# The residual of stage 1 added in PSUM by identity matmuls, in a three-stage perceiver layer

### Which function is being tuned?

```python
x = x + matmul(fake_quant(layernorm(x)), fake_quant(ctx))    # stage 1: ctx 2048 x 2048 for each row block
x = x + layernorm(x) @ (weight * block_mask).T               # stage 2: 2048 x 2048
h = layernorm(x)                                             # stage 3
x = x + (silu(h @ gate.T) * (h @ up.T)) @ down.T             # 7168 hidden, ternary weights with scales
# fake_quant(v, s, z) = (clip(round(v / s + z), 0, 255) - z) * s
```

### Which lines change?

x, divided by `s12` in place, is added to stage 1's sums by identity matmuls in the middle of each block's tiles. The statistics and the norms read the banks, with `s12` squared in the variance, and ScalarE copies the banks, times `s12`, to X. Some mask sums, ctx tiles and square roots change places. In the second half of stage 3's last product, one product (A22 times B21) is made in two halves of 256 columns in two banks.

```diff
+            def add_x(b):
+                pe.wait_ge(x_scaled, b + 1)
+                for j in range(NB):
+                    nc.tensor.matmul(bank[4 * b + j][:, :], ident[:, :], X[:, b, j * BANK:(j + 1) * BANK],
+                                     start=False, stop=False)
+            def between0():
                 pe.wait_ge(q_ready, 2)
                 transposes(1, 4)
+                add_x(0)
+            def between1():
+                transposes(0, 0, 0)
+                add_x(1)
...
-            stage1(0, transpose_q1)
+            stage1(0, between0)
-            stage1(1, lambda: transposes(0, 0, 0))
+            stage1(1, between1)
...
+            pe.wait_ge(x1_copied[0], NB)
             for j in range(NB):
                 nc.tensor.matmul(bank[j][:, :], ident[:, :], X[:, 0, j * BANK:(j + 1) * BANK],
...
+            def down4_in_halves(d):
...
+                for m in range(2):
+                    for t in range(4):
+                        for h in range(2):
+                            lo = t * BANK + m * BANK // 2
+                            last = nc.tensor.matmul(m4_bank(m)[:, m * BANK // 2:(m + 1) * BANK // 2],
+                                                    hid[g][:, A22, t0 + t, h, :],
+                                                    down_block(d, B21)[:, lo:lo + BANK // 2],
...
+                    if j == STEPS - 1:
+                        last.then_inc(m4_half, 1)
...
-                down_product(d, 6, A22, B21, m4_done)
+                if d < STEPS:
+                    down_product(d, 6, A22, B21, m4_done)
+                else:
+                    down4_in_halves(d)
...
-            context(*range(14, 24))
+            def x1_copies(b):
+                for j in range(NB):
+                    if b == 0:
+                        act.wait_ge(x1_read, j + 1)
+                    else:
+                        act.wait_ge(*((sum_done, 4 + j) if j < NB - 1 else (conv_used, 2 * KT)))
+                    nc.scalar.activation(X[:, b, j * BANK:(j + 1) * BANK], bank[4 * b + j][:, :], ACT.Identity,
+                                         bias=0.0, scale=s12).then_inc(x1_copied[b], 1)
+            context(*range(14, 23))
+            x1_copies(0)
             root(2, 0)
+            context(23)
             context(*range(24, 28))
...
             mask_sum(0, 0, 0)
+            x1_copies(1)
             mask_sum(1, 0, 1)
-            mask_sum(2, 0, 2)
             root(3, 1)
             act.wait_ge(shift_ready, 1)
             for j in range(NB // 2, NB):
-                nc.scalar.activation(L[:, 1, j * BANK:(j + 1) * BANK], X[:, 1, j * BANK:(j + 1) * BANK],
+                nc.scalar.activation(L[:, 1, j * BANK:(j + 1) * BANK], bank[4 + j][:, :],
                                      ACT.Identity, bias=shift, scale=rstd[1]).then_inc(act_norm_ready, 1)
+            mask_sum(2, 0, 2)
             fp32_copies(12, 1)
...
-            for k in range(2, 4):
-                mask_sum(k + 1, (k + 1) // 4, (k + 1) % 4)
-                weights_high(k, k % 4, True)
+            weights_high(2, 2, True)
+            mask_sum(3, 0, 3)
+            weights_high(3, 3, True)
+            mask_sum(4, 1, 0)
             x_high(8, SPLIT.stop)
...
+            def scaled_x(b):
+                vec.tensor_scalar(X[:, b, :], X[:, b, :], r12, None, ALU.mult).then_inc(x_scaled, 1)
...
-            context(6, 7, 8)
+            context(6, 7)
+            scaled_x(0)
+            context(8)
...
-            context(*range(14, 19))
-            residual(1, 0, s12, ALU.mult, (conv_used, KT),
-                     between={1: lambda: context(19), 3: lambda: context(20), NB: lambda: context(21)})
-            inverse_root(2, 0, 1.0)
+            context(14, 15)
+            scaled_x(1)
+            context(16, 17, 18)
             for j in range(NB):
-                normalised(0, slice(j * BANK, (j + 1) * BANK)).then_inc(norm_ready, 1)
+                dve.wait_ge(*((sum_done, 1 + j) if j < NB - 1 else (conv_used, KT)))
+                last = vec.bn_stats(stats[:, 0, 6 * j:6 * j + 6], bank[j][:, :]).then_inc(x1_read, 1)
                 if j % 2:
-                    context(22 + j // 2)
-            context(24, 25, 26)
+                    context(19 + j // 2)
+            dve.wait_ge(x1_read, NB)
+            scaled_variance(0)
+            context(21, 22)
+            inverse_root(2, 0, s12)
+            for j in range(NB):
+                normalised_bank(0, j, x1_copied[0])
+                if j % 2:
+                    context(23 + j // 2)
+            context(25, 26)
...
             mask_weights_0(0, 1, 2, 3)
-            residual(4, 1, s12, ALU.mult, (conv_used, 2 * KT))
-            normalise_half(3, 1, 1.0)
+            for j in range(NB):
+                dve.wait_ge(x1_copied[1], j + 1)
+                last = vec.bn_stats(stats[:, 1, 6 * j:6 * j + 6], bank[4 + j][:, :])
+            then(last)
+            scaled_variance(1)
+            normalise_half(3, 1, s12, copied=x1_copied[1])
...
-            dve.wait_ge(m4_done, done(QUADS + len(DOWN) - 1))
             for m in range(2):
                 part = slice(m * BANK // 2, (m + 1) * BANK // 2)
-                vec.tensor_tensor(c21_out[:, part], down_bank(1, 6)[:, part],
+                dve.wait_ge(m4_half, m + 1)
+                vec.tensor_tensor(c21_out[:, part], m4_bank(m)[:, part],
                                   down_scale[:, low1 + part.start:low1 + part.stop], ALU.mult).then_inc(c_scaled, 1)
-            for m in range(2):
-                part = slice(m * BANK // 2, (m + 1) * BANK // 2)
                 add_out(9 + m, 1, c21_out[:, part], low1 + part.start, BANK // 2)
```

More of the change, by code:

```diff
@@ L142, in perceiver_layer @@
         correction = [col(37 + b) for b in range(B)]
+        r12, s12_sq, s12_half = col(40), col(41), col(42)
         bank = [es.enter_context(nc.psum_tensor(f"bank{n}", [P, BANK], F32)) for n in range(8)]
@@ L183, in perceiver_layer @@
         weight_used = sem("weight_used")
+        x_scaled = sem("x_scaled")
+        x1_read = sem("x1_read")
+        x1_copied = [sem(f"x1_copied{b}") for b in range(B)]
         x2_copied = sem("x2_copied")
@@ L206, in perceiver_layer @@
         m4_done = sem("m4_done")
+        m4_half = sem("m4_half")
         c11_part = sem("c11_part")
@@ L249, in down_bank, with m4_bank @@
             return bank[(7 * u + pos) % 8]
+        def m4_bank(m):
+            return down_bank(1, 6) if m == 0 else down_bank(0, 6)
         def done(n):
@@ L479, in stage1 @@
                             last.then_inc(sum_done, 1)
-            def transpose_q1():
+            def add_x(b):
[4 more added lines that the diff above has]
+            def between0():
                 pe.wait_ge(q_ready, 2)
                 transposes(1, 4)
+                add_x(0)
+            def between1():
+                transposes(0, 0, 0)
+                add_x(1)
             pe.wait_ge(q_ready, 1)
@@ L640, in down_product @@
                 last.then_inc(signal, 1)
+            def down4_in_halves(d):
+                u, j = DOWN[d]
+                g, t0 = j // 2, 4 * (j % 2)
+                if j == 0:
+                    pe.wait_ge(down_step, 7)
+                for m in range(2):
[5 more added lines that the diff above has]
+                                                    down_block(d, B21)[:, lo:lo + BANK // 2],
+                                                    start=j == 0 and t == 0 and h == 0,
+                                                    stop=j == STEPS - 1 and t == 3 and h == 1, skip_group_check=True)
+                    if j == STEPS - 1:
+                        last.then_inc(m4_half, 1)
+                if j < STEPS - 1:
+                    last.then_inc(m4_done, 1)
             def down1(d):
@@ L931, in more_constants @@
             def more_constants():
-                vec.tensor_tensor(s12, s1, s2, ALU.mult)
+                then(vec.tensor_tensor(s12, s1, s2, ALU.mult))
+                vec.reciprocal(r12, s12)
+                then(vec.tensor_tensor(s12_sq, s12, s12, ALU.mult))
+                vec.tensor_scalar(s12_half, s12_sq, -0.5, None, ALU.mult)
                 then(vec.tensor_scalar(zc2, z2, 0.0, QMAX, ALU.max, ALU.min))
@@ L945, in variance, with scaled_variance @@
                 vec.tensor_scalar(half_var[b], mean_var[b][:, 1:2], EPS, -0.5, ALU.add, ALU.mult)
+            def scaled_variance(b):
+                then(vec.bn_aggr(mean_var[b], stats[:, b, :]))
+                vec.tensor_scalar(var_eps[b], mean_var[b][:, 1:2], s12_sq, EPS, ALU.mult, ALU.add).then_inc(var_ready, 1)
+                vec.tensor_scalar(half_var[b], mean_var[b][:, 1:2], s12_half, -0.5 * EPS, ALU.mult, ALU.add)
             def inverse_root(n, b, scale):
@@ L964, in normalise, with normalised_bank, normalise_half @@
                     normalised(b, slice(j * BANK, (j + 1) * BANK)).then_inc(norm_ready, 1)
-            def normalise_half(n, b, scale, banks=False):
```

(11 more changed lines are left out.)

### What does the profiler show before the change?

How to read it: one execution, slowest core, us unless ns; L and a number is a source line. 1 busy time by engine, 2 the same in 40 slices (tenths; PEclk the granted TensorE clock), 3 DMA queues, 4 the chain that set the end, 5 groups by cost and what they waited for, 6 DMA issues and landing times.

```text
span 720.3 us, 11432 instructions
## 1 busy us (share of the span) xinstructions
PE 682.2 (95%) x4642; PEld 490.7 (68%) x4642; DVE 554.5 (77%) x647; ACT 292.6 (41%) x401; POOL 114.6 (16%) x177
## 2 busy tenths in 40 slices
PE   2787889999999999999999999999999999999997
PEld 1342446888688888888888888888885444444443
DVE  5897789999899877677677767776789898594337
ACT  5998868877444333323232323233355132100000
POOL 0010000003103313211321232122010111121100
PEclk9999999999999999999999999999999999999999
DMA  8999997999939999999999999998873989999981
GB/s 366 418 419 421 420 422 298 421 420 331 211 57 182 211 211 201 165 173 197 153 168 174 197 158 162 173 196 144 153 150 48 174 167 182 215 176 235 172 151 58
DMA packets 49962, 161.21 MB, mean 224 GB/s; under 512 B 4216, under 2 KB 4472, under 8 KB 41464
## 3 DMA queue, kind: packets, MB, share of 16 engines
q0 software_dynamic: 38528, 88.09, 67.7%
q1 hardware_dynamic: 11376, 72.41, 24.5%
q10 hardware_dynamic: 8, 0.00, 0.0%
HBM read 246.47 MB, written 2.10 MB: 345 GB/s over the span
## 4 chain that ended last, share of the span: by engine, by line
PE 71%; DVE 11%; DMA 8%; ACT 5%; issue 4%; DVEq 0%; POOL 0%; ACTq 0%; SPq 0%; POOLq 0%
PE bank L555 39%; PE bank L636 19%; PE bank L499 9%; DMA raw<-in_ctx 2%; DMA raw<-in_mask_t 2%; ACT q L717 2%; PE bank L502 2%; DMA ring_odd<-in_up 2%; DMA ring<-in_down 1%; DVE conv L1015 1%; PE bank L448 1%; DVE hid_a L1275 1%; DVE stats L940 1%; PE bank L441 1%; DMA X<-in_x 1%
## 5 line engine op out<-in xcount | busy, mean ns | idle before, releaser
L555 PE MATMUL bank<-xc,ring 128*128 128x256 f16 x2016 | 222.7, 273 | 0.1
L555 PEld LDWEIGHTS bank<-xc,ring 128*128 128x128 f16 x2016 | 197.1, 98 | 23.7 <-issue 0.9
L555 PE MATMUL bank<-xc,ring_odd 128*128 128x256 f16 x1024 | 113.9, 273 | 0.8 <-ACT quad L874 0.8
L555 PEld LDWEIGHTS bank<-xc,ring_odd 128*128 128x128 f16 x1024 | 100.2, 98 | 12.6 <-issue 1.1
L448 PE MATMUL bank<-conv,xt 128*128 128x512 f16 x256 | 59.8, 387 | 14.7 <-DVE conv L1015 13.0
L717 ACT ACTIVATE q<-raw,small 128x2048 uint8<-128x2048 f32 x32 | 65.6, 2091 | 4.7 <-DMA raw<-in_ctx 4.6
L448 PEld LDWEIGHTS bank<-conv,xt 128*128 128x128 f16 (+1 forms) x256 | 25.0, 99 | 48.5 <-issue 19.0
L405 POOL DMA_DIRECT2D ring<-in_down x56 | 30.6, 548 | 163.2 <-PE bank L636 141.8
L366 POOL DMA_DIRECT2D ring<-in_gate x28 | 20.4, 727 | 224.6 <-ACT raw L751 112.6
L636 PE MATMUL bank<-ring,hid_c 128*128 128x512 f16 x224 | 49.7, 379 | 0.0
L636 PE MATMUL bank<-ring,hid_a 128*128 128x512 f16 x224 | 48.9, 379 | 0.5 <-DVE ring L1347 0.5
(11 more groups left out here) (140 smaller groups left out, 943.6 us busy)
## 6 DMA issues: line engine op xcount, KB each, us to landing
raw<-in_ctx SPq DMA_DIRECT2D x32, 1024.0 KB, 17.5
ring<-in_down POOLq DMA_DIRECT2D x56, 512.0 KB, 7.9
raw<-in_mask_t SPq DMA_DIRECT2D x16, 1024.0 KB, 14.4
raw<-in_w_t SPq DMA_DIRECT2D x15, 1024.0 KB, 12.5
ring<-in_gate POOLq DMA_DIRECT2D x28, 512.0 KB, 11.0
ring<-in_up POOLq DMA_DIRECT2D x28, 512.0 KB, 13.4
ring_odd<-in_gate POOLq DMA_DIRECT2D x26, 512.0 KB, 10.9
ring_odd<-in_up POOLq DMA_DIRECT2D x26, 512.0 KB, 12.9
```

The costliest lines, as they stand in the source:

```text
L555: last = nc.tensor.matmul(to[:, g * 2 * P:(g + 1) * 2 * P], w_block(n, x, p)[:, g, k, :], xc[:, c, k, :, :].rearrange("p h r -> p (h r)"), ...
```

### What were the times without the change?

| | us |
|---|---|
| median of 3 runs | 721.71 (721.45 to 721.78) |
| the profiled execution's own time | 722.12 |
| its span in the profile | 720.3 |
| TensorE busy (share of the span) | 682.2 (95%) |
| VectorE busy | 554.5 (77%) |
| ScalarE busy | 292.6 (41%) |
| chain that ended last, by engine | TensorE 71%, VectorE 11%, DMA 8%, ScalarE 5% |

### What happened to the run time?

New time over old: 0.9959, so close to no change.

| | before | changed |
|---|---|---|
| median, us (17 runs each) | 721.83 | 719.57 |
| ratio, with its 95% interval | | 0.9959 (0.9949 to 0.9968) |
| profiled execution: own time / span, us | 722.12 / 720.3 | 719.81 / 718.0 |
| TensorE busy, us | 682.2 | 687.0 |

The kernel is faster by 0.41% (0.32 to 0.51), about 3.0 us of 722, or 2.3 us by the medians; the ratio leaves out two disturbed executions of the changed kernel (906.68 and 1874.58 us) and is not the quotient of the medians. TensorE has more work than before and the kernel still ends sooner.

A forecast was written before the change was run, and what follows sets the result against it. The prediction took TensorE to bound the kernel where the change acts. From 721.71 us it took 1.3 us kept at the second product and 0.7 us at the end: 719.7 us, 718.6 to 721.3 in 8 of 10 cases.

The forecast's parts named there:

- the added identity matmuls would cost TensorE 1.8 us of their 3.6: Stage 1: four added identity matmuls priced at 3.6 us, 1.8 us of it absorbed by TensorE's earlier 3.09 us idle time.
- the 2.75 us stop would close: Between row block 0's identity matmuls and row block 1's transposes: norm near 103.3 us, so TensorE's 2.75 us gap closes.
- the transposes, their input ready, would need 2.0 us instead of 3.24: Transposes of row block 1: 2.0 us instead of 3.24 with input ready; with the closed gap, 4.0 us gained.
- TensorE would reach the three-pass product 2.2 us sooner: Start of stage 2's second product: 4.0 us gained, less the unabsorbed part of 3.6 us, gives 2.2 us sooner.
- only 1.3 of it would stay: Weight tile 4 in stage 2: VectorE held back to about 128.6 us, so 1.3 us of the 2.2 us is kept.
- the strongest way to slower: Stage 1: none of 3.6 us absorbed, ScalarE's copies push last conv tiles back 1.5 us; 723.4 us; slower given 0.13.
- the last product in halves would save 0.7 us: Kernel's end: first half scaled and added while the second runs; final 0.75 us additions and one scaling shrink, saving 0.7 us.

### Why the prediction came out right in the whole, and which of its steps missed

The main cause: TensorE no longer stops 2.75 us between stages 1 and 2 for the norm of row block 1, and no longer runs at half its clock behind that stop. Times here are counted from the start of ctx tile 22 on ScalarE, since the stream of loads does not stand at the same place in each execution. The square root of this norm ran at 36.93 us and now runs at 33.88. From its first matmul of stage 2 to the three-pass product TensorE took 23.26 us and now takes 18.52. Of these 4.74 us, 2.75 are the stop and 1.75 the transposes and matmuls behind it. These ran at a granted clock of 0.50 for some 3 us and now run at 1.00, which is 1.30 of the 1.75: with the mask sum moved alone they took 12.10 us at 1.00, before 13.40, now 11.65. Stage 2 begins 1.88 us later for the added identity matmuls, so 2.86 us are left.

Two things had to go together to bring the norm forward. VectorE no longer adds x to the sums ahead of the variance, and ScalarE no longer sums a mask tile, which lands near 102 us, ahead of the root. With the mask sum moved alone, the kernel of before gained 1.3 us (ratio 0.9982, 0.9973 to 0.9990), since the root then waited for the variance, at 35.89 us; TensorE's stop was 1.76 us and its clock stayed at 1.00. With everything but that move, it gained nothing measurable (0.9997, 0.9989 to 1.0006), since the root then waited for the mask, at 36.84 us. Together they gave 3.0 us (0.9959, 0.9949 to 0.9968).

How much of the 3.0 us the clock gives in a usual execution stays open, as it does not fall in each. Of 23 executions of the kernel before, 13 had a mean granted clock of 0.995 or less and took 722.5 us in the mean; 8 had 0.999 or more and took 721.4. The profiled one, at 0.995, had two stretches at 0.50, this one and one in stage 1.

Point by point, counted in the same way:

- That the added identity matmuls would cost TensorE 1.8 us of their 3.6, the rest going into earlier idle time: right in these two traces. Four took 3.44 us in the chain, and stage 2 began 1.88 us later. VectorE, rid of the additions, had conv tiles ready sooner, so TensorE had two of them left between its last stop of stage 1 (2.71 us, 3.09 before) and the transposes, where it had three. In both traces the clock fell to 0.50 behind that stop; with the mask sum put back it did not, and stage 2 began only 1.10 us later than before. With the identity matmuls placed earlier, it began 2.20 us sooner than in the changed kernel, and the kernel took 718.36 us.
- That the 2.75 us stop would close: right; TensorE's chain has no stop there any more.
- That the transposes, their input ready, would need 2.0 us instead of 3.24: they took 1.75, but the reason missed. TensorE was busy all through them before, at a mean granted clock of 0.59. With the mask sum moved alone they again started on the first part of the norm, at a clock of 1.00, and took 1.99. So about 1.25 us of the difference is the clock and 0.24 the input.
- That TensorE would reach the three-pass product 2.2 us sooner: 2.86. The terms missing are the last 0.25 us of these transposes and 0.46 us from the matmuls of weight tile 1, which took 10.36 us before and 9.90 after, from their first start to the next group's, most of it again by the clock (0.96 before; at 1.00, with the mask sum moved alone, 10.00 us).
- That only 1.3 of it would stay, because VectorE's low half of weight tile 4 would be later than before: wrong, and this is the step that failed. All of it stayed (2.88 us at tile 4). By the forecast's own figures, wanted at about 130.2 us and ready at 128.6, some 1.6 us would have stayed, not 1.3. VectorE did wait there, 2.45 us for the second piece of x's high half, as forecast. But it had come out of the norm 2.44 us sooner (36.46 instead of 38.90). So tile 3's masked weights, for which ScalarE waits, came 3.17 us sooner (46.64 instead of 49.81). The mask sum that now stands ahead of the second piece took 2.08 us of that back, and the piece was begun 1.09 us sooner (52.08 instead of 53.17). The low half began 1.27 us sooner (58.79 instead of 60.06), its first part ready 0.4 us ahead of TensorE. The limit itself is real: with the added matmuls placed earlier, TensorE stopped for exactly this low half, and of 1.72 us it kept 1.20.
- That on the strongest way to slower ScalarE's copies of the banks would push the last ctx tiles back 1.5 us: they did not. The copies took 0.60 us each, ScalarE worked off its lag at 2.0 us a tile while one landed each 2.49, and it was done with the last ctx tile at 24.48 us instead of 25.26.
- That the last product in halves would save 0.7 us: the trace shows 0.62, from the last matmul to the end of the span (3.39 us instead of 4.01, and 4.02 again with this part alone undone). In the times it is not shown: undoing it left the ratio at 0.9958 (0.9945 to 0.9971).

The forecast of 719.7 us stands beside 719.57 measured, partly by offsets. The traces add up to 2.88 + 0.62 = 3.5 us, where the forecast had 2.0; the ratio says 3.0 (2.3 to 3.7) and the medians 2.3. The closeness to 0.13 us is therefore chance; the direction and the closing of the stop are not.

### What carries over to other kernels?

When a small operation waits for two chains, here a root for a variance and for its place in ScalarE's queue behind a load, shortening one of them buys only the difference to the other: take both, or measure each alone before crediting either. A stop of an engine can cost more than its length: here the 2.75 us stop was followed by matmuls at half the clock, which cost 1.3 us more. So read the granted clock in narrow stretches behind a stop before putting slow instructions down to late input. Added work on a bounding engine is best put ahead of its last idle time, which can then take some of it up. And where a stage is fed by DMA, compare two traces from an event that the stream paces, since the same program stood 0.86 us apart in two executions.

### What did the runs show of the hardware?

VectorE's norm of 512 fp32 columns slowed when it read a bank instead of SBUF: two took 1.52 us in place of 0.99. The Trainium skill's "VectorE: DVE Perf Modes", section "Why PSUM operands drop a tier", says that an fp32 operand in PSUM leaves only the slowest mode; the trace agrees. The statistics did not slow: two took 1.29 us from the banks and 1.28 from X. ScalarE went the other way, 1.45 us for two norms from the banks and 1.52 from SBUF.

An identity matmul of 512 fp32 columns took 0.86 us (3.44 us for four), 4.0 times the 0.216 us of an f16 one (56 in 12.09 us). The Trainium skill's "FP8 and Floating Point Precision", section "TensorE Precision Notes", has true fp32 as four passes through the array, and the trace agrees. It is why these four matmuls weigh as much as two whole ctx tiles.

TensorE's granted clock fell to 0.50 (1.2 GHz) soon after it had stopped 3.09 and 2.75 us in the kernel before, 3.11 us in that kernel with the mask sum moved alone, and 2.71 us in the changed one. It stayed at 1.00 (2.4 GHz) behind later stops of 1.76 us (mask sum moved alone) and 1.97 us (mask sum put back). It is not the same in each execution: two kernels with the program of the changed one in stage 1 stopped 2.70 us there, and in one of them the clock fell (last product whole), in the other it did not (mask sum put back).
